# A graph kernel's forward stage: two gather buffers fewer, a longer one-hot ring, a third bank for sums

**Profile.** The page is one execution under the profiler, slowest core; times in us unless marked ns, Lnnn a source line. Parts: engine busy times, 40 slices in busy tenths (PEclk is TensorE's granted clock), DMA queues, the critical chain, the costliest instruction groups (busy, mean ns, idle before and its releaser), DMA issues.

```text
span 3864.1 us, 76376 instructions
## 1 busy us (share of the span) xinstructions
PE 3236.6 (84%) x21136; PEld 2770.9 (72%) x21137; DVE 2460.4 (64%) x3368; ACT 993.2 (26%) x1538; POOL 2832.6 (73%) x4645
## 2 busy tenths in 40 slices
PE   6999999999999978997777777777767777777775
PEld 4999999999999977886555656566655556655554
DVE  6899999999999998886666652232253343433333
ACT  3555555555555544441111111111110000000000
POOL 2777777777777740007888888888788888888886
PEclk8999999999999999999999999999989999999999
DMA  5666666666666644665555565555533333333333
GB/s 167 175 176 176 176 173 175 175 173 173 172 173 170 172 116 147 207 207 149 157 150 156 155 150 165 157 155 152 151 97 99 99 99 99 99 99 99 99 99 111
DMA packets 322748, 569.93 MB, mean 147 GB/s; under 512 B 73896, under 2 KB 218392, under 8 KB 322584
## 3 DMA queue, kind: packets, MB, share of 16 engines
q0 software_dynamic: 137984, 411.19, 38.0%
q1 hardware_dynamic: 182732, 154.33, 12.4%
q10 hardware_dynamic: 1868, 2.52, 0.2%
HBM read 452.43 MB, written 115.41 MB: 147 GB/s over the span
## 4 chain that ended last, share of the span: by engine, by line
POOL 40%; PE 40%; issue 13%; DVE 1%; DMA 1%; POOLq 1%; ACT 1%; DVEq 0%; SPq 0%; ACTq 0%
POOL hr L491 18%; PE pc L722 14%; POOL fa L476 9%; PE pa L732 6%; PE pu L712 5%; POOL ws L476 5%; PE pg L696 4%; POOL gslot L455 3%; PE pu L704 3%; PE pu L829 3%; PE pg L829 3%; POOL rows_b L476 2%; POOL rows_a L476 2%; PE pc L829 1%; PE pc L684 1%
## 5 line engine op out<-in xcount | busy, mean ns | idle before, releaser
L436 POOL DMA_INDIRECT fa<-ptab,slot x784 | 775.0, 988 | 325.5 <-issue 252.9
L491 POOL DMA_INDIRECT hr<-proj,gslot x784 | 761.1, 971 | 129.7 <-issue 129.6
L476 POOL DMA_INDIRECT fa<-proj,gslot x400 | 388.1, 970 | 299.9 <-issue 299.5
L722 PE MATMUL pc<-ws,hr 128*128 128x256 f32 x4704 | 602.9, 284 | 0.0
L722 PEld LDWEIGHTS pc<-ws,hr 128*128 128x128 f32 x4704 | 569.2, 189 | 0.5 <-issue 0.5
L732 PE MATMUL pa<-fa,onehot 128*128 128x256 f32 x904 | 241.6, 416 | 129.9 <-issue 54.2
L1087 DVE TENSOR_TENSOR acc<-acc,pa 128x256 f32 x196 | 82.2, 419 | 405.5 <-PE pa L732 404.6
L774 PE MATMUL pu<-hr,fa 128*128 128x258 f32 x1056 | 247.9, 387 | 104.0 <-issue 59.0
L732 PEld LDWEIGHTS pa<-fa,onehot 128*128 128x128 f32 x904 | 176.6, 203 | 189.8 <-issue 165.7
L774 PE MATMUL pg<-hr,fa 128*128 128x258 f32 x1040 | 241.6, 384 | 82.0 <-issue 64.6
L1054 DVE SCALAR_TENSOR_TENSOR fa<-pc,base,src_f 128x1024 f32<-128x1024 f32 (+1 forms) x210 | 261.8, 1248 | 75.8 <-issue 66.9
(11 more groups left out here) (166 smaller groups left out, 5979.5 us busy)
## 6 DMA issues: line engine op xcount, KB each, us to landing
proj<-fa SPq DMA_DIRECT2D x400, 256.0 KB, 2.4
fa<-in_ea_t SPq DMA_DIRECT2D x196, 128.0 KB, 3.6
fa<-ptab,slot POOLq DMA_INDIRECT x784
hr<-proj,gslot POOLq DMA_INDIRECT x784, 2.8
fa<-in_Wrel SPq DMA_DIRECT2D x32, 256.0 KB, 3.1
ptab<-fa SPq DMA_DIRECT2D x25, 256.0 KB, 2.0
fa<-proj,gslot POOLq DMA_INDIRECT x400
ws<-proj,gslot POOLq DMA_INDIRECT x192
```

Source lines behind the costliest of these rows:

```text
L436: pool.indirect_dma_start(pbuf[:, n % 2, j, :], None, ptab[:, :], bass.IndirectOffsetOnAxis(ap=slot[:, n, j:j + 1], axis=0)).then_inc(s_ga ...
L476: pool.indirect_dma_start(gbuf[n][:, j, :], None, proj[0][:, :], bass.IndirectOffsetOnAxis(ap=gslot[:, at, j:j + 1], axis=0)).then_inc(s_g ...
L491: pool.indirect_dma_start(raw2[:, n, j, 0:H], None, proj[1][:, :], bass.IndirectOffsetOnAxis(ap=gslot2[:, n, j:j + 1], axis=0)).then_inc(s ...
L722: last = nc.tensor.matmul(pc[:, j, :], uT[:, par, a, j // 2, kk, j % 2 * P:(j % 2 + 1) * P], w2s[:, c, kk, :], start=False, stop=(j == jj ...
```

**Starting point.**

| what | before |
| --- | --- |
| median of three runs | 3866.98 us |
| the profiled execution's own time, and its span | 3866.16 us, 3864.1 us |
| busy: PE, VectorE, ScalarE, GpSimd | 3236.6, 2460.4, 993.2, 2832.6 us |
| first and last forward gather start | 1750.5 us, 2795.2 us |
| one forward gather, one index copy (median) | 0.97 us, 0.19 us |
| sum products of the forward stage, first start | 1774.9 us |
| gather DMA, from issue to landing | 2.8 us |
| chain that ended last | GpSimd 40%, TensorE 40%, issue 13% |

**Reference program.**

```python
h = jnp.maximum(_layernorm(x, axis=-1), 0.0)              # first layer: gated messages, summed by dst
x = x + _L0_gnn_ref(h, edge_index, edge_attr_64, ...)
h = jnp.maximum(_layernorm(x, axis=-1), 0.0)

def _typed_pass(feat, W, bias, src_idx, dst_idx, etypes, norm_per_edge, n):
    proj = jnp.einsum('ni,rio->rno', feat, W)             # 16 relations
    m = proj[etypes, src_idx] + bias
    m = m * norm_per_edge[:, None]
    return segment_sum(m, dst_idx, num_segments=n)

s = feat @ loop_weight
m_forward = _typed_pass(feat, Wf, forward_bias, src, dst, etypes, norm_f, n)
m_backward = _typed_pass(feat, Wb, backward_bias, dst, src, etypes, norm_b, n)
x = x + (s + s + self_bias) + m_forward + m_backward
```

**Modification.** The ring of gather buffers has six places instead of eight; `rows_a` and `rows_b` leave it, and so the wait for `s_sb` goes. The one-hots have six places (`onehot`, a new buffer, and two halves of `rows_a`) instead of two, and the further one its own. They are made four supertiles ahead of the addition instead of one. Sums go to three banks in turn instead of two, further sums to a fourth. The projections have three PSUM banks instead of five, which changes the order of ScalarE's copies in the node stage, too. One sorting step stands behind each supertile's addition, where two stood ahead of every second one-hot.

```diff
-RF = 8
+RF = 6
+FB = 3
         gbuf = [t.rearrange("p (j f) -> p j f", j=J) for t in
                 [fa[:, n * J * H:(n + 1) * J * H] for n in range(GS)]
-                + [rows_a[:, :], ws[:, 1, ...], rows_b[:, :], ws[:, 0, ...]]]
+                + [ws[:, n, :, :].bitcast(F32)... for n in (1, 0)]]
+        onehot1 = [onehot[:, n, :, :] for n in range(3)] + [onehot_f[:, :, :]] + [
+            rows_a[:, n * SE:(n + 1) * SE].rearrange("p (j n) -> p j n", j=J) for n in range(2)]
+        further_onehot1 = src_t[:, 0:SE].bitcast(F32).rearrange("p (j n) -> p j n", j=J)
         pslots = [pu[:, 0, :], pu[:, 1, :], pg[:, 0:2, :].rearrange("p j f -> p (j f)"),
-                  pg[:, 2:4, :].rearrange("p j f -> p (j f)"), pc[:, 0:2, :].rearrange("p j f -> p (j f)")]
+        sums1 = [pa[:, 0, 0:H], pa[:, 1, 0:H], pg[:, 2, :]]
...
# evacuate (ScalarE)
-            copy(pstage[n]..., pslots[n]).then_inc(s_pev[n], 1)
+            copy(pstage[n]..., pslots[b % 3]).then_inc(s_pev[n], 1)
# GpSimd, forward gathers
+            pool.sem_inc(s_add[1], 1)
+            pool.sem_inc(s_agg[1], 2)
-            pool.wait_ge(s_sb, 1)
                 if past(s, RF):
-                    pool.wait_ge(s_agg[1], s - RF + 2)
+                    pool.wait_ge(s_agg[1], s - RF + 4)
# ScalarE, node stage
-                    if g >= 2 and n >= 1:
-                        evacuate(act, nc.scalar.copy, 0, group(g - 2)[n - 1])
+                    if g >= 2 and n < GB:
+                        evacuate(act, nc.scalar.copy, 0, group(g - 2)[n])
# TensorE, sums
+            def sum_projections(s, n, rnd, w):
+                lo, hi, wx = w
+                pe.wait_ge(s_oh[1], s + 1)
+                pe.wait_ge(s_gath[1][n], 16 * J * (rnd + 1))
+                if past(s, FB):
+                    pe.wait_ge(s_add[1], s - FB + 2)
+                products(sums1[n % FB], onehot1[n], [gbuf[n]]).then_inc(s_agg[1], 1)
+                with pe.If(hi > lo):
+                    with pe.Fori(lo + 1, hi + 1) as b:
+                        pe.wait_ge(s_xadd[1], wx + b)
+                        pe.wait_ge(s_xoh[1], wx + b)
+                        products(further_sums, further_onehot1, [gbuf[n]]).then_inc(s_xagg[1], 1)
# TensorE, projections
-                if b >= 5 or past(q, 1):
-                    pe.wait_ge(s_pev[n], 5 * q + b // 5)
+                if b >= 3:
+                    pe.wait_ge(s_pev[(b - 3) % 5], 5 * q + (b - 3) // 5 + 1)
+                elif past(q, 1):
+                    pe.wait_ge(s_pev[(4, 2, 3)[b]], 5 * q)
# VectorE, one-hots and additions
+            def compare1(s, n, w):
+                lo, hi, wx = w
+                if past(s, GS):
+                    dve.wait_ge(s_agg[1], s - RF + 3)
+                match_nodes(onehot1[n], iota_p[:, 0:P], lo, s, dst_f).then_inc(s_oh[1], 1)
# VectorE, the loop
-                        if m % 2 == 1:
-                            with dve.If(i < 2):
-                                sort_region(i, u, m // 2)
-                        one_hot(1, s, m % 2, dst_f, w[m % GS + 1])
-                        add_sums(1, s - 1, 1 - m % 2, dst_f, H, w[m % GS])
+                        compare1(s, (GS + QS * u + m) % RF, w[m % GS + GS])
+                        add1(2 * QS * i + QS * u + m, (QS * u + m) % RF, w[m % GS])
+                        with dve.If(i < 2):
+                            sort_region(i, u, m)
```

More of the change, by code:

```diff
@@ L48 @@
 assert ST % GS == 0 and COLS % RG == 0 and ST % RG == 0 and SI == S1 * (NQ // 2) + 2 == 2 * (S2 + QS)
-assert (ST - GS) % RS == 0 and (ST - GS) % (2 * RF) == 0 and 2 * QS % RF == 0
+assert (ST - GS) % RS == 0 and (ST - GS) % (2 * RF) == 0 and 2 * QS % RF == 0 and 2 * QS % FB == 0
 def gnn_program(nc, x, dst_l, src_l, typ_l, ea_t, W1, b1, W2, b2, Wg, bg, gamma, beta,
@@ L90, in gnn_program @@
         brow, gamma_b, beta_b = rows_a[:, 0:2 * H], rows_a[:, 2 * H:3 * H], rows_a[:, 3 * H:4 * H]
-        rows_b = sb("rows_b", [P, 4 * H])
-        fbias_b, sbias_b = rows_b[:, 0:H], rows_b[:, H:2 * H]
+        fbias_b = sb("fbias_b", [P, H])
+        sbias_b = sb("sbias_b", [P, H])
+        onehot_f = sb("onehot_f", [P, J, P])
         ident = sb("ident", [P, P])
@@ L127, in gnn_program @@
                 [fa[:, n * J * H:(n + 1) * J * H] for n in range(GS)]
-                + [rows_a[:, :], ws[:, 1, :, :].bitcast(F32).rearrange("p c f -> p (c f)"), rows_b[:, :],
-                   ws[:, 0, :, :].bitcast(F32).rearrange("p c f -> p (c f)")]]
+                + [ws[:, n, :, :].bitcast(F32).rearrange("p c f -> p (c f)") for n in (1, 0)]]
+        onehot1 = [onehot[:, n, :, :] for n in range(3)] + [onehot_f[:, :, :]] + [
+            rows_a[:, n * SE:(n + 1) * SE].rearrange("p (j n) -> p j n", j=J) for n in range(2)]
+        further_onehot1 = src_t[:, 0:SE].bitcast(F32).rearrange("p (j n) -> p j n", j=J)
         pstage = [fa[:, 4224 + n * 512:4736 + n * 512].rearrange("p (r f) -> p r f", r=2) for n in range(5)]
@@ L162, in gnn_program @@
         pa = pb("pa", [P, 2, SE])
-        pslots = [pu[:, 0, :], pu[:, 1, :], pg[:, 0:2, :].rearrange("p j f -> p (j f)"),
-                  pg[:, 2:4, :].rearrange("p j f -> p (j f)"), pc[:, 0:2, :].rearrange("p j f -> p (j f)")]
+        pslots = [pu[:, 0, :], pu[:, 1, :], pg[:, 0:2, :].rearrange("p j f -> p (j f)")]
+        sums1 = [pa[:, 0, 0:H], pa[:, 1, 0:H], pg[:, 2, :]]
         pair_sums = [pu[:, :, :], pg[:, :, :].rearrange("p (a j) f -> p a (j f)", a=2), pa[:, :, :]]
@@ L267, in evacuate @@
                 eng.wait_ge(s_pst[n], 16 * 5 * q)
-            copy(pstage[n].rearrange("p r f -> p (r f)"), pslots[n]).then_inc(s_pev[n], 1)
+            copy(pstage[n].rearrange("p r f -> p (r f)"), pslots[b % 3]).then_inc(s_pev[n], 1)
         def supertiles(eng):
@@ L724, in core, with products @@
                 last.then_inc(s_core, 1)
-            def products(k, bank, at, parts):
-                keys = onehot if k else onehot0
+            def products(out, keys, parts):
                 todo = [(j, rows) for rows in parts for j in range(J)]
@@ L731, in products, with counted, sum_messages, sum_messages_further @@
                     _, _, width = rows.shape
-                    last = nc.tensor.matmul(pa[:, bank, 0:width], keys[:, at, j, :], rows[:, j, :],
+                    last = nc.tensor.matmul(out[:, 0:width], keys[:, j, :], rows[:, j, :],
                                             start=(n == 0), stop=(n == len(todo) - 1))
                 return last
-            def sum_edges(k, s, par, rows, arrived, w):
+            def counted(par):
+                return [msg_all[:, par, 0, :, :], msg[:, par, 1, :, :]]
+            def sum_messages(s, par, w):
                 lo, hi, wx = w
-                pe.wait_ge(s_oh[k], s + 1)
-                pe.wait_ge(*arrived)
+                pe.wait_ge(s_oh[0], s + 1)
+                pe.wait_ge(s_mlo, s + 1)
                 if past(s, 2):
[L742 to L746, removed]
+                    pe.wait_ge(s_add[0], s - 1)
+                pe.wait_ge(s_xadd[0], wx + lo + 1)
+                products(pa[:, par, :], onehot0[:, par, :, :], counted(par)).then_inc(s_agg[0], 1)
+            def sum_messages_further(par, w):
                 lo, hi, wx = w
@@ L750, in sum_further @@
                     with pe.Fori(lo + 1, hi + 1) as b:
-                        pe.wait_ge(s_xadd[k], wx + b)
-                        pe.wait_ge(s_xoh[k], wx + b)
-                        products(k, 1 - par, 2, rows).then_inc(s_xagg[k], 1)
-            def counted(par):
-                return [msg_all[:, par, 0, :, :], msg[:, par, 1, :, :]]
[L758 to L766, removed]
+                        pe.wait_ge(s_xadd[0], wx + b)
+                        pe.wait_ge(s_xoh[0], wx + b)
+                        products(pa[:, 1 - par, :], onehot0[:, 2, :, :], counted(par)).then_inc(s_xagg[0], 1)
+            def sum_projections(s, n, rnd, w):
[10 more added lines that the diff above has]
+                        products(further_sums, further_onehot1, [gbuf[n]]).then_inc(s_xagg[1], 1)
             def sum_backward(s, n, rnd, w):
@@ L819, in project @@
             def project(q, u, b, d):
-                n = b % 5
-                if b >= 5 or past(q, 1):
-                    pe.wait_ge(s_pev[n], 5 * q + b // 5)
+                if b >= 3:
+                    pe.wait_ge(s_pev[(b - 3) % 5], 5 * q + (b - 3) // 5 + 1)
+                elif past(q, 1):
+                    pe.wait_ge(s_pev[(4, 2, 3)[b]], 5 * q)
                 if d:
-                    nc.tensor.matmul(pslots[n].rearrange("p (r f) -> p r f", r=2), ones_k[:, :],
+                    nc.tensor.matmul(pslots[b % 3].rearrange("p (r f) -> p r f", r=2), ones_k[:, :],
                                      bias_k[:, 1:2, :].to_broadcast([P, 2, H]), start=True, stop=False)
@@ L828, in project @@
                     for kk in range(HK):
-                        last = nc.tensor.matmul(pslots[n], hT[:, a, kk, b * P:(b + 1) * P], wsp[:, u, c, kk, :],
```

(72 more changed lines are left out.)

**After the run.** New time over old: 1.0062, so slower.

The changed kernel took 3889.51 us, the median of eight runs (3886.83 to 3894.96), against 3865.14 us for the kernel before beside it: ratio 1.0062, 95% interval 1.0051 to 1.0073. It is slower by 24 us. The profiled executions have spans of 3890.1 and 3864.1 us, 26.0 apart; the changed kernel's (3891.9 us) was 2.4 us above its median, the one before (3866.16 us) 1.0 us above.

The account below looks back on a forecast made before the run. GpSimd was taken to bound the forward gathers. Two fewer supertiles without index copies cost +0.6 us and node-stage copies save 2 us, about -1.5 us in sum: 3865.5 us, range 3856 to 3875.

Parts of the forecast that it names:

- where the change acts: Between the first forward gather at about 1750 us and the last at about 2796 us, where GpSimd sets the pace.
- ScalarE's 13.6 us wait for a store: Forward gather loop: covered by three projection banks, 16 us, and then by some 14 us of slack for TensorE.
- two copies slip under the projections: Node stage: two copies per group hidden under projections, about 0.5 us saved in each of four groups, 2 us.
- strongest counter-case: Node stage: VectorE's late scales delay ScalarE's copies, adding two 1.4 us projections per group; about 3878 us; slower given 0.15.
- GpSimd paces the forward stage: Forward gathers: GpSimd sets the pace, 1.32 us a gather, about 1,040 us for 196 supertiles.
- The ring of six: Forward gathers: six buffers leave TensorE some 14 us to be late; waits seen are at most 2.1 us for a gather.
- The one-hots ahead, the third bank for sums and the spread sorting steps: Forward gathers: VectorE about 60% and TensorE 79% busy, so these only fill idle time of engines off the path.

**Why the prediction was wrong.**

The forecast was 3865.5 us with a range of 3856 to 3875, no change by 0.7; the kernel took 3889.51 us, 24 us slower than before.

**The main cause.** The change cut the PSUM banks of the projections from five to three, and this acts not only in the loop for which it was made, but in the two stages ahead of it, which decide when the first gather can start. Three banks put alone into the kernel before (with the order of copies that they bring) made it 3891.85 us; five banks given back to the forward projections alone, with everything else of the change kept, made it 3863.26 us. In the profiles the first forward gather moved by 27.1 us (1750.5 to 1777.6), and nothing behind it grew longer by more than 1.3 us.

**The step that failed: where the change acts.** The prediction put the change between the first and the last forward gather. Outside the node stage it asked of the banks only whether they cover ScalarE's 13.6 us wait for a store in that loop. It never priced them between 1507 and 1746 us, where the same helpers, `project` (TensorE's products) and `evacuate` (ScalarE's copies), run for relations 1 to 7: a term put at nothing without a reason, and it measured 18.3 us. TensorE was busy there 219.45 of 220 us, so nearly every wait is lost time. The diff showed it: `pslots` and `project` have no argument that limits them to the loop.

**What the missing term is made of.** From the first product of relation 1 to the end of relation 7, the time grew by 18.3 us: 258.0 us (1515.49 to 1773.48) in place of 239.7 (1506.61 to 1746.28). It has two parts.
- 14.0 us: at the start of each relation ScalarE waits 4.3 to 5.7 us for the next weights' DMA and casts them for 1.05 us before its first copy. A projection takes 1.36 us, so five banks hold 6.8 us of work, and three hold 4.1. The waits of 1.4 to 2.9 us at the fourth projection add up to 11.8 us. With the cast put behind the fifth copy they were gone, the stage was 14.0 us shorter and the kernel took 3875.00 us.
- 4.3 us, the rest: 25 blocks over three banks put block 24 and the next block 0 on the same bank, so TensorE waits 0.68 us for a copy at every relation's start. The waits left with the later cast were 4.8 us in seven; a relation took 34.97 us there (1582.00 to 1616.97), where 25 projections of 1.36 us make 34.0. The whole stage was 6.0 us over seven times 34.0, of which six such starts make 5.8; the kernel before was 1.7 us over. That leaves 4.3 us. That this part is the shared bank is read from the rows: a rotation that runs on from one relation to the next was not tried.

The Trainium skill, "PSUM — Partial Sum Buffer", section "PSUM bank collisions raise a hardware error", asks that PSUM be guarded by bank between TensorE's writes and another engine's reads. This kernel does so, and 0.68 us is what the guard costs when two neighbours share a bank; no run here shows an unguarded one.

**The node stage: wrong sign.** The forecast had two copies slip under the projections and save 2 us. From its first transposes to relation 1 the stage took 70.0 us against 61.3 before, 8.7 us more. The prediction's own strongest counter-case was the right mechanism: ScalarE reaches those copies only after VectorE's scales, and the fourth and fifth projections of a group come onto the chain. It priced it at 2.8 us in each of four groups, 11 us; its time of 3878 us lacked the projection stage, and it was given a chance of 0.15. With five banks for relation 0 alone, and the copies left in their new place, the stage took 61.6 us and the kernel 3883.05 us, 6.5 us less than the changed one, so it is the banks and not the place of the copies. The stage's projections took 8.9 us more: 4.8 us of waits for copies, and 4.1 us of matmuls that ran longer, with a granted clock of 0.84 in place of 0.97 from 1480 to 1500 us. The split differs between the profiled kernels with three banks: 7.9 and 1.1 us in the kernel before with the bank cut alone, 4.6 and 2.9 us with the later cast. The forecast left the clock out.

**The sum.** 8.7 us in the node stage and 18.3 us in relations 1 to 7 make 27.1 us, the delay of the first gather, within a tenth. Of these 1.2 us came back in the forward stage and 0.9 us at the step to the backward gathers, and the backward gathers took 1.3 us more; the rest is in the tail. The spans differ by 26.0 us and the medians by 24.

**What was right.** GpSimd paces the forward stage, at 1.33 us a gather before and after (1044.7 and 1043.5 us for 784; the forecast had 1.32): it was 87.9 us busy in a hundred in both. The ring of six was long enough; buffers held by TensorE cost 0.3 us in the whole stage, 0.7 us before. The one-hots ahead, the third bank for sums and the spread sorting steps filled idle time off the path: TensorE's and VectorE's waits changed and the stage took 1043.5 us instead of 1044.7. With the banks given back to the forward projections, the rest of the change took 3863.26 against 3866.14 us, ratio 0.9993 (0.9984 to 1.0003), which is no difference that was shown. So what the change aimed at brought nothing that could be measured: it helps engines that already waited for GpSimd.

**What to carry to other kernels.**

When a diff shrinks a resource that a helper uses, list every stage that calls the helper, and price the cut first in the stage where the helper's engine is busy all the time. Here the number of banks needed was not set by the steady copy (0.59 us in 1.36 us) but by the longest time for which the copying engine does something else; a cast that waits for a DMA can stand behind the first copies, which gave back 14 of 27 us without a bank. Check, too, that the number of buffers and the number of turns do not put a round's last and the next one's first on the same buffer.

**What the runs showed of the hardware.**

In the changed kernel the short stalls left TensorE's clock up: over 1520 to 1770 us, with waits of 0.7 to 2.9 us, the granted clock was 1.00, the upper level of 2.4 GHz, as in the kernel before (1520 to 1740 us). It is not sure to stay there. In the kernel before with three banks, which has the same fourteen waits, the stretch from 1660 to 1680 us was granted 0.91; behind a wait of 1.79 us, twelve matmuls took 4.60 us in place of 3.02, and that relation was 1.8 us longer than the one before it (38.68 us against 36.84). Why it fell there and in none of the other thirteen places is open.

```profile
1660.00:1680.00 20.00, 17.54 (x69) 13.71 (x68) 16.38 (x24) 7.29 (x13) 0.00 (x0) 0.91 0.54 177
1669.02 4.60 PE L829 MATMUL pu<-hr 128*128 128x512 f32 x12 [1.79 <-ACT fa L267]
```

A stall cost somewhat more than its idle time: with the later cast the only waits were 0.68 us per relation (0.77 at the first), and a relation took 0.97 us longer than its 25 projections of 1.36 us.
